# Wide attention layer: operands by head pairs, each head's scores from 64 rows of the array

## The chip, the core and the metric

One core of a Trainium2 chip runs the whole program in one launch. Its engines work beside each other and are ordered by semaphores alone: TensorE (PE, matrix products into PSUM), VectorE (DVE), ScalarE (ACT), GpSimd (POOL), and SyncE with the DMA queues. The metric is the device time of one execution in microseconds; a lower time is better.

## What is computed

Four transformer layers follow each other on 2048 tokens of width 256. Only the second, the wide one, is touched. Its attention has 16 heads of 64 columns over a window of 512 tokens (the 2048 tokens are four batches of 512), with a layer norm on each head's queries and keys:

```python
q = _ln(qkv[:, :, 0].transpose(0, 2, 1, 3), qn_g, qn_b)
k = _ln(qkv[:, :, 1].transpose(0, 2, 1, 3), kn_g, kn_b)
v = qkv[:, :, 2].transpose(0, 2, 1, 3)
scores = jnp.einsum('bhnd,bhmd->bhnm', q, k) / jnp.sqrt(jnp.float32(HD))
attn = jax.nn.softmax(scores, axis=-1)
o = jnp.einsum('bhnm,bhmd->bhnd', attn, v)
```

All of it is float32. A mixture of experts follows in the same layer; the layers before and after (narrow ones, 16 heads of 16 columns) have code of their own.

## The kernel before

Each engine has its own program, written out in order; waits on semaphores tie them together. There is no scheduler: what stands first on an engine runs first. The wide layer is eight passes: for each batch i, twice eight heads (j = 0, 1). A score is worked out twice. The first scores (queries in rows, `first_scores`, L1589) serve only for each query's maximum over its keys, which DVE takes from PSUM (`maxima`, L1454). The negative maxima are split in two 16-bit parts (`m.NEGP`, L1460 and L1461), turned by PE into rows (`turn_maxima`, L1599) and copied by ACT into operand rows (L1333). The second scores (keys in rows, `second_scores`, L1608 and L1610) contain the maximum as one more product, so ACT takes the exponential straight from PSUM (L1341) into `m.PT`. PE then weighs the values (`weigh`, L1625) with the high 16 bits of PT and with a low part, `m.PL`, that DVE makes for one key tile in four and POOL for three (L1275).

Float32 accuracy comes from pairs of 16-bit numbers. ACT writes a head pair's normed and scaled queries and keys, turned by PE (`turn_heads`, L1550), to `m.FT` (`operand`, L1313): 128 rows, the even head in the upper 64, the odd head in the lower. From it DVE builds for each head, in `first_parts` (L1428 to L1433), operands of 128 rows: QS1 holds the high part of q in the head's own 64 rows and its remainder in the other 64, KS1 the high part of k in both, QS2 the high part of q again, and POOL puts the remainder of k into KS2 (`remainder`, L1240). One product of 128 rows with QS1 and KS1 thus gives high times high plus low times high, and one with QS2 and KS2 high times low and, in two of the other rows, the maximum.

```python
dve.tensor_copy(m.QS1[own, h, :], m.FT[own, 0, :]).then_inc(L.s_hi, 1)
dve.tensor_copy(m.KS1[own, h, :], m.FT[own, 1, :]).then_inc(L.s_hi, 1)
dve.wait_ge(L.s_hi, 2 * k + 2)
dve.tensor_copy(m.QS2[own, h, :], m.QS1[own, h, :]).then_inc(L.s_hi2, 1)
dve.tensor_tensor(m.QS1[other, h, :], m.FT[own, 0, :], m.QS1[own, h, :], ALU.subtract).then_inc(L.s_hi2, 1)
dve.tensor_copy(m.KS1[other, h, :], m.KS1[own, h, :]).then_inc(L.s_hi2, 1)
```

Two PSUM banks hold first scores and two hold second scores, used in turn by the tiles of one head. First scores run three heads ahead of second scores (`LEAD`), weighing two heads behind (`LAG`), operands four ahead (`AHEAD`), and PT and PL have three buffers. `m.FT` has one: the next pair's operand waits until DVE and POOL have read it. Between passes come the last two heads' weighing, the projection to the next q, k and v, head norms on DVE, the output projection, two residual adds (L1500), and the operands of the next pass's first heads (`prepare`). In passes with j = 1 DVE also does the next batch's layer norm, in five portions inside the loop over heads (`norm_in`).

## Time and profile before

| what | value |
|---|---|
| runs | 2998.51 us median of 3 (2998.01 to 2999.78) |
| profiled execution, span | 3003.7 us |
| PE busy | 2169.7 us (72%), 16433 products |
| DVE busy | 1897.4 us (63%), 4245 instructions |
| ACT busy | 915.5 us (30%) |
| POOL busy | 1002.6 us (33%) |
| mean granted TensorE clock | 0.777 of full speed |

The profiled execution has no time beside its span, which is 5.2 us above the median of the runs. Busy times are sums over stages with different limits, so a share of the whole span says little of one stage. Products overlap in PE's pipeline: their lengths add up to more than the time they hold PE, and the distance between two starts is the price of one.

### The profile page before, as it was taken

The page shows a single profiled execution, that of the slowest core. Times are in us where ns is not written, and L with a number is a line of the kernel's source. Part 1 is how long each engine was busy: PE and PEld are TensorE (multiplying, and loading weights), DVE is VectorE, ACT ScalarE, POOL GpSimd, SP SyncE. Part 2 cuts the span into 40 slices and gives each one's busy share as a digit, 9 for nine tenths or more (in the row PEclk, how much of TensorE's full clock was granted, in tenths as well). Part 3 has the DMA queues.
Part 4 walks back from the last instruction along what each step waited for, and adds up shares of the span by engine and source line. Part 5 has one row for each costly group of instructions (what it writes and reads, how often), then busy time and mean ns, then how long its engine had stood idle before and what let it go on. Part 6 is the DMA issues. An engine that isn't in the chain of part 4 may idle for free.

```text
span 3003.7 us, 46653 instructions
## 1 busy us (share of the span) xinstructions
PE 2169.7 (72%) x16433; PEld 1366.3 (45%) x16433; DVE 1897.4 (63%) x4245; ACT 915.5 (30%) x1281; POOL 1002.6 (33%) x786
## 2 busy tenths in 40 slices
PE   3677776877587687687687379277877787777876
PEld 2243443434254354354345367154545555454554
DVE  3775758594867867867865442275764747575662
...
GB/s 151 29 26 40 1 64 1 109 1 65 22 1 1 9 1 1 9 1 1 8 1 10 78 122 103 94 42 63 30 33 71 3 109 2 64 14 51 36 29 28
DMA packets 74060, 114.60 MB, mean 38 GB/s; under 512 B 5356, under 2 KB 67180, under 8 KB 69752
## 3 DMA queue, kind: packets, MB, share of 16 engines
...
## 4 chain that ended last, share of the span: by engine, by line
PE 31%; issue 25%; DVE 22%; DMA 8%; POOL 7%; ACT 4%; SPq 3%; DVEq 0%; POOLq 0%; ACTq 0%
DMA KS<-parts 7%; PE PS L1535 4%; POOL PL L949 4%; PE PS L1625 3%; DVE NEG L857 3%; SPq L593 3%; DVE m_NEG L1454 2%; PE PS L1015 2%; PE PS L1947 2%; PE PS L1958 2%; DVE m_QS L1432 2%; POOL QKP L656 2%; PE PS L980 2%; PE PS L1589 2%; PE PS L1043 2%
## 5 line engine op out<-in xcount | busy, mean ns | idle before, releaser
L949 POOL TENSOR_TENSOR PL<-PT 128x512 f16<-128x512 f32 (+2 forms) x320 | 416.7, 1308 | 865.8 <-ACT PT L741 848.8
L857 DVE TENSOR_REDUCE NEG<-PS 128x1 f32<-128x512 f32 (+4 forms) x640 | 369.0, 605 | 206.1 <-PE PS L1015 143.4
L1015 PE MATMUL PS<-KS,QS 96*128 96x512 bf16 (+3 forms) x768 | 315.2, 455 | 238.1 <-DMA KS<-parts 109.6
L741 ACT ACTIVATE PT<-PS 128x1024 f32<-128x1024 f32 (+1 forms) x320 | 285.3, 895 | 405.6 <-PE PS L1043 271.3
L1043 PE MATMUL PS<-QS,KS 98*128 98x512 bf16 (+3 forms) x768 | 272.8, 457 | 57.1 <-ACT QS L732 56.3
L1275 POOL TENSOR_TENSOR m_PL<-m_PT 128x512 f16<-128x512 f32 x192 | 207.5, 1091 | 140.5 <-ACT m_PT L1341 136.1
L1015 PEld LDWEIGHTS PS<-KS,QS 96*128 96x128 bf16 x768 | 81.4, 115 | 347.1 <-DVE NEG L857 169.6
L1589 PE MATMUL PS<-m_KS,m_QS 128*128 128x512 f16 x256 | 122.4, 491 | 160.2 <-DVE m_NEG L1454 129.3
L732 ACT COPY QS<-PS 2x1024 bf16<-2x1024 bf16 x96 | 96.4, 1004 | 414.3 <-PE PS L1029 412.9
L911 DVE TENSOR_TENSOR TMP<-PS,G 128x512 f32<-128x512 f32 x48 | 33.2, 692 | 298.3 <-PE PS L1132 239.9
L1341 ACT ACTIVATE m_PT<-PS 128x512 f32<-128x512 f32 x256 | 150.3, 597 | 224.2 <-PE PS L1610 222.5
L1064 PE MATMUL PS<-VP,PT 128*128 128x34 f16 x2176 | 193.1, 193 | 35.2 <-DVE OSUM L875 24.2
L1064 PEld LDWEIGHTS PS<-VP,PT 128*128 128x128 bf16 x2176 | 166.7, 108 | 94.8 <-issue 47.6
L1535 PE MATMUL PS<-m_wqkv,m_HT 128*128 128x512 f32 x384 | 174.1, 604 | 16.8 <-DVE m_QKN L1419 12.1
L1125 PE MATMUL PS<-OT,w_fc 128*128 128x512 f32 x384 | 173.2, 610 | 13.9 <-ACT OT L752 13.9
L1064 PE MATMUL PS<-VP,PL 128*128 128x34 f16 x2176 | 180.3, 187 | 0.0
L1454 DVE TENSOR_REDUCE m_NEG<-PS 128x1 f32<-128x512 f32 x256 | 165.5, 683 | 16.5 <-PE PS L1589 13.6
L1132 PE MATMUL PS<-w_fc,PT 128*128 128x256 f32 x768 | 169.0, 381 | 9.3 <-ACT PT L758 9.3
L1064 PEld LDWEIGHTS PS<-VP,PL 128*128 128x128 f16 x2176 | 154.2, 109 | 42.7 <-issue 33.7
L949 DVE TENSOR_TENSOR PL<-PT 128x512 f16<-128x512 f32 (+1 forms) x192 | 137.8, 718 | 41.4 <-ACT PT L741 38.7
L1132 PEld LDWEIGHTS PS<-w_fc,PT 128*128 128x128 f32 x768 | 144.9, 190 | 38.5 <-ACT PT L758 19.3
L1625 PEld LDWEIGHTS PS<-m_VP,m_PT 128*128 128x128 bf16 x2048 | 136.3, 99 | 55.6 <-issue 15.5
...
## 6 DMA issues: line engine op xcount, KB each, us to landing
...
```

Source lines behind the costliest of these rows:

```text
L741: act.activation(n.PT[:, h % PB, b0:b0 + wd], PS[:, bank:bank + 2, :].rearrange("p a b -> p (a b)")[:, 0:wd], ACT.Exp, scale=L.scale).then ...
L857: dve.tensor_reduce(n.NEG[:, j, t0:t0 + nt], PS[:, k % 2, 0:nt * keys].rearrange("p (a b) -> p a b", b=keys), AX.X, ALU.max, negate=True). ...
L949: eng.tensor_tensor(n.PL[:, h % PB, c0:c1], n.PT[:, h % PB, c0:c1], high(n.PT, h)[:, c0:c1], ALU.subtract)\
L1015: mm = pe.matmul(PS[:, k % 2, col:col + nk], n.QS[0:KROWS, h, t * P:(t + 1) * P], n.KS[0:KROWS, h, k0:k0 + nk], start=True, stop=not L.causal)
L1043: mm = pe.matmul(out, n.KS[:, h, kt * P:(kt + 1) * P], n.QS[:, h, q0:q0 + nq], start=True, stop=not L.causal)
L1064: mm = pe.matmul(PS[:, 6, c0:c0 + 2 * VW], weights[:, a:a + P], n.VP[:, k, h, :, :].rearrange("p s d -> p (s d)"), start=k == ks[0] and pa ...
L1132: mm = pe.matmul(PS[:, 6 + t // 2, (t % 2) * D:(t % 2 + 1) * D], n.GT[:, c, t * P:(t + 1) * P], w.fc2[:, c, :], start=c == 0, stop=c == HC ...
L1275: eng.tensor_tensor(n.PL[:, h % PB, b0:b0 + wd], n.PT[:, h % PB, b0:b0 + wd], high(n.PT, h)[:, b0:b0 + wd], ALU.subtract).then_inc(s_ready, 1)
L1454: dve.tensor_reduce(m.NEG[:, h % 2, s:s + 1], PS[:, s % 2, :], AX.X, ALU.max, negate=True)\
L1535: mm = pe.matmul(PS[:, 3 * (t % 2) + a, :], m.HT[:, c, t * P:(t + 1) * P], m.wqkv[:, c, c0:c0 + WHC], start=c == 0, stop=c == C2 - 1)
L1589: pe.matmul(PS[:, s % 2, :], m.QS1[:, h, s * P:(s + 1) * P], m.KS1[:, h, :], start=True, stop=True).then_inc(L.s_a_full, 1)
L1625: mm = pe.matmul(PS[:, 6, t * WVW:(t + 1) * WVW], weights[:, a:a + P], m.VP[:, v, s, h, :], start=s + part + v == 0, stop=(s, part, v) == ...
```

## The change

Operands are kept per head pair, as ACT writes them: QH and KH (high parts, two DVE casts of all 128 rows) and QL and KL (remainders, two POOL subtractions). A product takes one head's 64 rows of such an operand; the even head's uses the upper 64 rows of the array, the odd head's the lower. First scores are high times high alone. Second scores are three products (high by high, high by low, low by high), and a fourth of 64 rows brings the maximum, from QN and a constant KN. A step is one tile of both heads of a pair: bank e belongs to head e, and all loops go by steps of pairs, first scores six steps ahead (`A_LEAD`), weighing a pair behind. PT and PL have four buffers.

```diff
--- before.py
+++ after.py
@@ -332,15 +331,18 @@
...
-                m.QS1 = sb("m_QS1", [P, WH, T], F16, within=s1)
-                m.KS1 = sb("m_KS1", [P, WH, T], F16, within=s1)
-                m.QS2 = sb("m_QS2", [P, WH, T], F16, within=s1)
-                m.KS2 = sb("m_KS2", [P, WH, T], F16, within=s1)
+                m.QH = sb("m_QH", [P, WP, T], F16, within=s1)
+                m.QL = sb("m_QL", [P, WP, T], F16, within=s1)
+                m.KH = sb("m_KH", [P, WP, T], F16, within=s1)
+                m.KL = sb("m_KL", [P, WP, T], F16, within=s1)
...
+                m.QN = sb("m_QN", [P, WP, T], F16, within=s1)
+                m.KN = sb("m_KN", [P, P], F16, within=s1)
...
-                m.PT = sb("m_PT", [P, PB, TT * T], within=s1)
-                m.PL = sb("m_PL", [P, PB, TT * T], F16, within=s1)
+                m.PT = sb("m_PT", [P, WPB, TT * T], within=s1)
+                m.PL = sb("m_PL", [P, WPB, TT * T], F16, within=s1)
...
@@ -1143,6 +1149,9 @@
...
+WP = WH // 2
+WPB = 4
+A_LEAD = 6
...
@@ -1231,31 +1237,30 @@
...
+    def remainders(i, j, p):
+
+        pair = i * PAIRS + j * WP + p
+        for a, (high_part, low_part) in enumerate(((m.QH, m.QL), (m.KH, m.KL))):
+            pool.wait_ge(L.s_hi, 2 * pair + a + 1)
+            pool.tensor_tensor(low_part[:, p, :], m.FT[:, a, :], high_part[:, p, :], ALU.subtract)\
+                .then_inc(L.s_ops, 1)
...
+            for p in range(WP):
+                if p + 2 < WP:
+                    remainders(i, j, p + 2)
+                for s in LOW_POOL:
+                    for e in (0, 1):
+                        wide_low_part(pool, g, L, i, j, p, e, s, L.s_lo_pool)
...
@@ -1325,23 +1328,22 @@
...
+            for p in range(WP):
+                pair = i * PAIRS + j * WP + p
+                act.wait_ge(L.s_neg_rows_psum, pair + 1)
+                for e in (0, 1):
+                    act.copy(m.QN[NEG_ROWS[e], p, :], PS[:, 7, :].bitcast(F16)[NEG_ROWS[e], 0:T])\
+                        .then_inc(L.s_neg_rows, 1)
...
+                    for e in (0, 1):
+                        h = 2 * p + e
+                        if h >= WPB and s == 0:
+                            act.wait_ge(L.s_pv_done, i * HEADS + j * WH + h - WPB + 1)
+                        act.wait_ge(L.s_b_full, pair * 2 * TT + 2 * s + e + 1)
+                        act.activation(m.PT[:, h % WPB, s * T:(s + 1) * T], PS[:, 2 + e, :], ACT.Exp,
+                                       scale=L.scale).then_inc(L.s_b_free, 1)
+                    if s == 0 and p + 2 < WP:
+                        operand(i, j, p + 2)
...
@@ -1421,21 +1423,17 @@
...
-    def first_parts(i, j, h):
...
-        dve.wait_ge(L.s_ft, 2 * (i * PAIRS + (j * WH + h) // 2) + 2)
-        dve.tensor_copy(m.QS1[own, h, :], m.FT[own, 0, :]).then_inc(L.s_hi, 1)
-        dve.tensor_copy(m.KS1[own, h, :], m.FT[own, 1, :]).then_inc(L.s_hi, 1)
-        dve.wait_ge(L.s_hi, 2 * k + 2)
-        dve.tensor_copy(m.QS2[own, h, :], m.QS1[own, h, :]).then_inc(L.s_hi2, 1)
-        dve.tensor_tensor(m.QS1[other, h, :], m.FT[own, 0, :], m.QS1[own, h, :], ALU.subtract).then_inc(L.s_hi2, 1)
-        dve.tensor_copy(m.KS1[other, h, :], m.KS1[own, h, :]).then_inc(L.s_hi2, 1)
+    def high_parts(i, j, p):
+
+        pair = i * PAIRS + j * WP + p
+        for a, part in enumerate((m.QH, m.KH)):
+            dve.wait_ge(L.s_ft, 2 * pair + a + 1)
+            dve.tensor_copy(part[:, p, :], m.FT[:, a, :]).then_inc(L.s_hi, 1)
...
+        for p in (0, 1):
+            high_parts(i, j, p)
...
@@ -1444,19 +1442,19 @@
...
+            def maxima(step):
+                p, t = divmod(step, TT)
+                pair = i * PAIRS + j * WP + p
+                if t == 0 and p > 0:
+                    dve.wait_ge(L.s_neg_parts, pair)
+                for e in (0, 1):
+                    dve.wait_ge(L.s_a_full, pair * 2 * TT + 2 * t + e + 1)
+                    dve.tensor_reduce(m.NEG[:, e, t:t + 1], PS[:, e, :], AX.X, ALU.max, negate=True)\
...
+                if t == TT - 1:
+                    dve.wait_ge(L.s_a_free, 2 + (pair + 1) * 2 * TT)
+                    if p > 0:
+                        dve.wait_ge(L.s_neg_rows_psum, pair)
...
@@ -1470,24 +1468,22 @@
...
-            maxima(0)
-            first_parts(i, j, 2)
-            maxima(1)
-            first_parts(i, j, 3)
-            maxima(2)
-            for h in range(WH):
-                if h + AHEAD < WH:
-                    first_parts(i, j, h + AHEAD)
-                if h + LEAD < WH:
-                    maxima(h + LEAD, range(TT // 2))
-                wide_low_parts(dve, g, L, i, j, h, LOW_DVE, L.s_lo_dve)
-                if h + LEAD < WH:
-                    maxima(h + LEAD, range(TT // 2, TT))
-                if h >= LAG:
-                    outputs(h - LAG)
-                if 2 <= h < 7 and j == 1 and not last:
-                    norm_in(i + 1, [h - 2])
...
+            for step in range(A_LEAD):
+                maxima(step)
+            for p in range(WP):
+                for q in range(TT):
+                    if p * TT + q + A_LEAD < WP * TT:
+                        maxima(p * TT + q + A_LEAD)
+                    if q == 0:
+                        for e in (0, 1):
+                            wide_low_part(dve, g, L, i, j, p, e, LOW_DVE[0], L.s_lo_dve)
+                        if p + 2 < WP:
+                            high_parts(i, j, p + 2)
+                    if p > 0 and q % 2 == 1:
+                        outputs(2 * p - 2 + q // 2)
+                    if p > 0 and j == 1 and not last and p * TT + q < TT + 5:
+                        norm_in(i + 1, [p * TT + q - TT])
...
@@ -1579,48 +1575,57 @@
...
+            def first_scores(step):
+                p, t = divmod(step, TT)
+                pair = i * PAIRS + j * WP + p
+                if t == 0:
+                    pe.wait_ge(L.s_hi, 2 * pair + 2)
+                for e in (0, 1):
+                    pe.wait_ge(L.s_a_free, pair * 2 * TT + 2 * t + e + 1)
+                    pe.matmul(PS[:, e, :], m.QH[OWN[e], p, t * P:(t + 1) * P], m.KH[OWN[e], p, :],
...
-            def second_scores(h, s):
-                if s == 0 and h % 2 == 0:
-                    pe.wait_ge(L.s_neg_rows, 2 * (i * PAIRS + j * WH // 2 + h // 2) + 2)
-                if h > 0 or s >= 2:
-                    pe.wait_ge(L.s_b_free, i * HEADS * TT + (j * WH + h) * TT + s - 1)
-                pe.matmul(PS[:, 2 + s % 2, :], m.KS1[:, h, s * P:(s + 1) * P], m.QS1[:, h, :],
-                          start=True, stop=False)
-                pe.matmul(PS[:, 2 + s % 2, :], m.KS2[:, h, s * P:(s + 1) * P], m.QS2[:, h, :],
-                          start=False, stop=True).then_inc(L.s_b_full, 1)
+            def second_scores(p, s):
+                pair = i * PAIRS + j * WP + p
+                if s == 0:
+                    pe.wait_ge(L.s_ops, 1 + 2 * pair + 2)
+                    pe.wait_ge(L.s_neg_rows, 2 * pair + 2)
+                keys = slice(s * P, (s + 1) * P)
+                for e in (0, 1):
+                    if p > 0 or s > 0:
+                        pe.wait_ge(L.s_b_free, pair * 2 * TT + 2 * s + e - 1)
+                    pe.matmul(PS[:, 2 + e, :], m.KH[OWN[e], p, keys], m.QH[OWN[e], p, :], start=True, stop=False)
+                for e in (0, 1):
+                    pe.matmul(PS[:, 2 + e, :], m.KH[OWN[e], p, keys], m.QL[OWN[e], p, :], start=False, stop=False)
+                for e in (0, 1):
+                    pe.matmul(PS[:, 2 + e, :], m.KL[OWN[e], p, keys], m.QH[OWN[e], p, :], start=False, stop=False)
+                for e in (0, 1):
+                    pe.matmul(PS[:, 2 + e, :], m.KN[OWN[e], :], m.QN[OWN[e], p, :], start=False, stop=True)\
+                        .then_inc(L.s_b_full, 1)
 
...
@@ -1631,25 +1636,23 @@
...
-            first_scores(0, range(TT))
-            first_scores(1, range(TT))
-            turn_heads(i, j, AHEAD // 2)
-            first_scores(2, range(TT // 2))
+            for step in range(TT):
+                first_scores(step)
+            turn_heads(i, j, 2)
+            for step in range(TT, A_LEAD):
+                first_scores(step)
             turn_maxima(0)
-            first_scores(2, range(TT // 2, TT))
-            for h in range(WH):
+            for p in range(WP):
                 for q in range(TT):
-                    if h + LEAD < WH:
-                        first_scores(h + LEAD, [q])
-                    second_scores(h, q)
-                    if h >= LAG and q > 0:
-                        weigh(h - LAG, [q - 1])
-                    if q == 1 and h % 2 == 1 and h + 1 < WH:
-                        turn_maxima(h + 1)
-                if h >= LAG:
-                    weigh(h - LAG, [TT - 1])
-                if h % 2 == 1 and h + AHEAD + 1 < WH:
-                    turn_heads(i, j, (h + AHEAD + 1) // 2)
+                    if p * TT + q + A_LEAD < WP * TT:
+                        first_scores(p * TT + q + A_LEAD)
+                    second_scores(p, q)
+                    if p > 0:
...
```

The order of PE's instructions in the loop, once weighing has begun, before (L1625 weighs, the `x2` are its two value parts):

```order
L1588 REGISTER_ALU
L1589 MATMUL PS<-m_KS,m_QS 128x512
L1608 MATMUL PS<-m_QS,m_KS 128x512
L1610 MATMUL PS<-m_QS,m_KS 128x512
L1625 MATMUL PS<-m_VP,m_PT 128x65 x2
L1625 MATMUL PS<-m_VP,m_PL 128x65 x2
L1625 MATMUL PS<-m_VP,m_PT 128x65 x2
L1625 MATMUL PS<-m_VP,m_PL 128x65 x2
```

and after (L1630 weighs):

```order
L1584 REGISTER_ALU
L1585 MATMUL PS<-m_KH,m_QH 128x512
L1584 REGISTER_ALU
L1585 MATMUL PS<-m_KH,m_QH 128x512
L1608 MATMUL PS<-m_QH,m_KH 128x512 x2
L1610 MATMUL PS<-m_QL,m_KH 128x512 x2
L1612 MATMUL PS<-m_QH,m_KL 128x512 x2
L1614 MATMUL PS<-m_QN,m_KN 128x512 x2
L1630 MATMUL PS<-m_VP,m_PT 128x65 x2
L1630 MATMUL PS<-m_VP,m_PL 128x65 x2
```

Between two stretches of weighing there stood three products of 128 rows for one head; now there are ten of 64 rows, alternating between the heads of a pair.

The order on DVE from one step of maxima to the next, early in a pass's loop, before:

```order
L1453 REGISTER_ALU
L1454 TENSOR_REDUCE m_NEG<-PS 128x1
L1457 REGISTER_ALU
L1460 TENSOR_SCALAR m_NEGP<-m_NEG 128x8
L564 REGISTER_ALU
L1461 SCALAR_TENSOR_TENSOR m_NEGP<-m_NEG,m_NEGP 128x8
L1428 CAST m_QS<-m_FT 64x512
L1429 CAST m_KS<-m_FT 64x512
L1430 ISA
L1431 COPY m_QS<-m_QS 64x512
L1432 TENSOR_TENSOR m_QS<-m_FT,m_QS 64x512
L1433 COPY m_KS<-m_KS 64x512
```

and after:

```order
L1451 REGISTER_ALU
L1452 TENSOR_REDUCE m_NEG<-PS 128x1
L1279 TENSOR_TENSOR m_PL<-m_PT 128x512 x2
L1430 ISA
L1431 CAST m_QH<-m_FT 128x512
L1430 REGISTER_ALU
L1431 CAST m_KH<-m_FT 128x512
L1451 REGISTER_ALU
L1452 TENSOR_REDUCE m_NEG<-PS 128x1
L1451 REGISTER_ALU
L1452 TENSOR_REDUCE m_NEG<-PS 128x1
L1455 ISA
```

The five operand instructions that stood there once a head are two casts once a pair; both low parts of the pair now stand ahead of them, and the next maxima behind them.

On DVE at the end of a pass's preparation stood, for each of two heads:

```order
L1419 TENSOR_TENSOR m_QKN<-PS,m_NS 128x512 x2
L1428 CAST m_QS<-m_FT 64x512
L1429 CAST m_KS<-m_FT 64x512
L1431 COPY m_QS<-m_QS 64x512
L1432 TENSOR_TENSOR m_QS<-m_FT,m_QS 64x512
L1433 COPY m_KS<-m_KS 64x512
```

and now, for the first two pairs:

```order
L1421 TENSOR_TENSOR m_QKN<-PS,m_NS 128x512 x2
L1431 CAST m_QH<-m_FT 128x512
L1431 CAST m_KH<-m_FT 128x512
L1431 CAST m_QH<-m_FT 128x512
L1431 CAST m_KH<-m_FT 128x512
```

The casts of the second pair there stand ahead of the two residual adds and read an operand that ACT writes only after POOL has read the first pair's.

## Rows read from the trace of the kernel before

**Rows 1.** The page's first line.
```profile
span 3003.7 us, 46653 instructions
```

**Rows 2.** Busy us (instructions) of each engine by stretch, clock; last row next pass.
```profile
core 0: us, PE busy (x) PEld busy (x) DVE busy (x) ACT busy (x) POOL busy (x), PEclk, DMA share, GB/s
1006.50:1020.70 14.20, 8.53 (x29) 3.38 (x30) 13.19 (x24) 3.74 (x5) 2.51 (x2) 0.63 0.11 38
1020.70:1058.00 37.30, 25.26 (x279) 14.14 (x277) 32.11 (x58) 15.80 (x26) 20.60 (x19) 0.87 0.01 1
1058.00:1070.20 12.20, 11.28 (x219) 7.99 (x218) 3.70 (x8) 7.99 (x14) 8.69 (x9) 1.00 0.01 2
1070.20:1080.70 10.50, 9.69 (x151) 6.61 (x148) 1.26 (x5) 1.13 (x3) 1.25 (x2) 1.00 0.01 3
1080.70:1108.00 27.30, 23.62 (x82) 13.17 (x82) 21.03 (x62) 10.59 (x20) 4.49 (x4) 1.00 0.00 0
1108.00:1115.40 7.40, 3.23 (x20) 2.66 (x18) 6.85 (x12) 1.45 (x2) 2.51 (x2) 1.00 0.00 0
1129.30:1183.80 54.50, 39.56 (x494) 23.29 (x493) 44.74 (x91) 23.73 (x40) 29.64 (x27) 0.84 0.01 1
```

**Rows 3.** DVE groups, 1006.5 to 1058: count | busy us, mean ns | idle.
```profile
L1454 DVE TENSOR_REDUCE m_NEG<-PS 128x1 f32<-128x512 f32 x32 | 20.7, 683 | 2.0 <-PE PS L1589 1.7
L1432 DVE TENSOR_TENSOR m_QS<-m_FT,m_QS 64x512 f16<-64x512 f32 x6 | 9.2, 1528 | 0.2
L1433 DVE COPY m_KS<-m_KS 64x512 f16<-64x512 f16 x6 | 3.4, 562 | 0.0
L1428 DVE CAST m_QS<-m_FT 64x512 f16<-64x512 f32 x6 | 2.5, 420 | 2.8 <-ACT m_FT L1313 2.7
L1429 DVE CAST m_KS<-m_FT 64x512 f16<-64x512 f32 x6 | 2.5, 416 | 0.0
L1431 DVE COPY m_QS<-m_QS 64x512 f16<-64x512 f16 x6 | 1.7, 288 | 0.2
```

**Rows 4.** PE's waits in the same stretch: total us, times, longest.
```profile
PE PS L1589 <- DVE m_NEG L1454: 14.9, 11, 3.9
```

**Rows 5.** Three lines over the whole span: ns min/median/max, first and last start.
```profile
L800 DVE CAST QKP<-QKF x48: 417/426/1381, 39.7 to 2833.1; 128x512 bf16<-128x512 f32 x48
L656 POOL TENSOR_TENSOR QKP<-QKF,QKP x48: 1204/1298/1336, 49.8 to 2840.9; 128x512 bf16<-128x512 f32 x48
L1275 POOL TENSOR_TENSOR m_PL<-m_PT x192: 1033/1040/1549, 797.0 to 1631.4; 128x512 f16<-128x512 f32 x192
```

**Rows 6.** Timeline of PE around transposes of the maxima: start, us, instruction.
```profile
1058.92 0.23 PE L1625 MATMUL PS<-m_VP,m_PT 128*128 128x65 f16 x2
1058.98 0.23 PE L1625 MATMUL PS<-m_VP,m_PL 128*128 128x65 f16 x2
1059.14 0.40 PE L1599 MATMUL PS<-identh,m_NEGP 128*2 128x128 f16 x8
1059.47 0.39 PE L1608 MATMUL PS<-m_QS,m_KS 128*128 128x512 f16 x1
1059.69 0.38 PE L1610 MATMUL PS<-m_QS,m_KS 128*128 128x512 f16 x1
```

**Rows 7.** Timeline of PE in a narrow layer, same transposes.
```profile
113.97 0.61 PE L1029 MATMUL PS<-identb,NEGP 128*2 128x128 bf16 x8 [1.31 <-DVE NEGP L866]
```

**Rows 8.** Timeline of ACT: exponentials, row copies, and one operand.
```profile
1060.11 0.60 ACT L1341 ACTIVATE m_PT<-PS 128x512 f32<-128x512 f32 x1 [0.83 <-PE PS L1610]
1061.64 1.18 ACT L1333 COPY m_QS<-PS 2x512 f16<-2x512 f16 x2
1067.17 1.08 ACT L1341 ACTIVATE m_PT<-PS 128x512 f32<-128x512 f32 x2 [0.80 <-PE PS L1610]
...
1113.79 1.45 ACT L1313 ACTIVATE m_FT<-PS,m_cols 128x512 f32<-128x512 f32 x2 [5.79 <-DVE m_KS L1433]
```

**Rows 9.** One line of the second scores: ns min/median/max.
```profile
L1608 PE MATMUL PS<-m_QS,m_KS x256: 377/379/634, 794.4 to 1629.8; 128*128 128x512 f16 x128
```

**Rows 10.** Timeline of PE: the turn of a head pair.
```profile
1014.25 1.92 PE L1550 MATMUL PS<-ident,m_QKN 128*128 128x128 f32 x8
```

More of the change, by code:

```diff
@@ L181, in wide_semaphores @@
     L.s_hi = sem("w_hi")
-    L.s_hi2 = sem("w_hi2")
     L.s_ops = sem("w_ops")
@@ L953, in high, with upper @@
 def high(PT, h):
-    return PT[:, h % PB, :].bitcast(BF16).rearrange("p (n two) -> p n two", two=2)[:, :, 1]
+    return upper(PT[:, h % PB, :])
+def upper(x):
+    return x.bitcast(BF16).rearrange("p (n two) -> p n two", two=2)[:, :, 1]
 def modulation(pe, g, L):
@@ L1214, in wide_pool @@
     m = g.m
-    pool.memset(m.QS2[:, :, :], 0.0).then_inc(L.s_ones, 1)
-    pool.memset(m.KS2[:, :, :], 0.0).then_inc(L.s_ones, 1)
+    pool.memset(m.QN[:, :, :], 0.0).then_inc(L.s_ones, 1)
+    pool.memset(m.KN[:, :], 0.0).then_inc(L.s_ones, 1)
     pool.wait_ge(L.s_ones, 2)
-    for odd in (0, 1):
-        pool.memset(m.KS2[NEG_ROWS[odd], :, :].rearrange("r (p two) t -> r p two t", two=2)[:, :, odd, :], NEG_UNIT)\
-            .then_inc(L.s_ones, 1)
-        pool.wait_ge(L.s_ones, 3 + odd)
+    for e in (0, 1):
+        pool.memset(m.KN[NEG_ROWS[e], :], NEG_UNIT).then_inc(L.s_ones, 1)
+        pool.wait_ge(L.s_ones, 3 + e)
     for v, fill in ((0, 1.0), (1, 0.0)):
@@ L1232, in values @@
                 .then_inc(L.s_vp, 1)
-    def remainder(i, j, h):
-        k, own = i * HEADS + j * WH + h, OWN[h % 2]
-        pool.wait_ge(L.s_lo_pool, 1 + len(LOW_POOL) * (i * HEADS + j * WH + max(0, h - AHEAD)))
-        pool.wait_ge(L.s_ops, 1 + k)
-        pool.wait_ge(L.s_hi, 2 * k + 2)
-        pool.tensor_tensor(m.KS2[own, h, :], m.FT[own, 1, :], m.KS1[own, h, :], ALU.subtract).then_inc(L.s_ops, 1)
+    def remainders(i, j, p):
[4 more added lines that the diff above has]
+                .then_inc(L.s_ops, 1)
     def prepare(i, j):
         values(i, j)
-        for h in (0, 1):
-            remainder(i, j, h)
+        for p in (0, 1):
+            remainders(i, j, p)
     prepare(0, 0)
@@ L1251, in body @@
         for j in (0, 1):
-            for h in range(2, AHEAD):
-                remainder(i, j, h)
-            for h in range(WH):
-                if h + AHEAD < WH:
-                    remainder(i, j, h + AHEAD)
-                pool.wait_ge(L.s_ops, 1 + i * HEADS + j * WH + min(WH, h + AHEAD + 1))
-                wide_low_parts(pool, g, L, i, j, h, LOW_POOL, L.s_lo_pool)
+            for p in range(WP):
[4 more added lines that the diff above has]
+                        wide_low_part(pool, g, L, i, j, p, e, s, L.s_lo_pool)
             if j == 0:
@@ L1385, in wide_vector @@
     dve.sem_inc(L.s_o_free, 1)
-    for s in (L.s_resid, L.s_lo_pool, L.s_ops, L.s_hi2):
+    for s in (L.s_resid, L.s_lo_pool, L.s_ops):
         dve.sem_inc(s, 1)
@@ L1598, in turn_maxima @@
+            def turn_maxima(p):
+                pair = i * PAIRS + j * WP + p
+                pe.wait_ge(L.s_neg_parts, pair + 1)
+                if p > 0:
+                    pe.wait_ge(L.s_neg_rows, 2 * pair)
+                for e in (0, 1):
                     for t in range(TT):
-                        mm = pe.transpose(PS[:, 7, :].bitcast(F16)[NEG_ROWS[a], t * P:(t + 1) * P], m.NEGP[:, a, t, :],
+                        mm = pe.transpose(PS[:, 7, :].bitcast(F16)[NEG_ROWS[e], t * P:(t + 1) * P], m.NEGP[:, e, t, :],
```

89 lines of the change are left out of this document (24 added, 65 removed).

## Prediction

> **What bounds the kernel now.** I read the page's head first: a span of 3003.7 us [rows 1], with no engine busy for all of it, so the question belongs to the stage that the change touches, the wide layer. It is eight passes (four batches, two halves of eight heads). Next I cut one j = 0 pass at its turning points and asked for the busy time of each engine in each piece [rows 2]. In order: until the first second scores (14.2 us) DVE is busy 13.19; until the last maximum (37.3) DVE 32.11 and PE only 25.26; then 12.2 in which DVE has nothing left and PE is busy 11.28; then 10.5 in which the last two heads are weighed around a projection. After that come 27.3 us of norms and projection that the change leaves alone, and 7.4 us for the next pass's first operands, with DVE busy 6.85. So for 59 of the 109 us that the six pieces make, the pass goes at DVE's pace. The groups of DVE's instructions in 51.5 of these us [rows 3] show on what: 20.7 us of maxima, and 9.2 + 3.4 + 2.5 + 2.5 + 1.7 = 19.3 us of operand copies for six heads, 3.21 us a head. PE's waits there say the same [rows 4]: 14.9 us for DVE's maxima.
>
> **What goes and what comes.** On DVE five instructions per head go. Two casts per pair come, 128x512 from f32 to 16 bits. The same cast stands in another layer at a median of 0.43 us, and the 64-row ones here took 0.42 [rows 3, 5], so rows are free: 0.86 a pair, 0.43 a head. DVE is given 2.78 us on each of 64 heads, 178 us. That isn't the gain, since another limit comes first. On POOL two 128-row remainders a pair (1.30 each [rows 5]) replace two 64-row ones of like length; the low parts stay 6 a pair of 1.04. ACT's work is the same. The large memsets ahead of the layer shrink; they run beside the first projection, so I count nothing. The fourth PT/PL buffer only loosens a wait.
>
> On PE a step now holds both heads. Counted in array slots of 512 columns, before and after: first scores 2, then 1 if the two halves run side by side; second scores 4, then 4. Do they run side by side? No row shows 64-row products. The nearest: the eight transposes of the maxima go to two column groups of the array here, and span 0.40 us [rows 6], of which 0.22 is the length of one; the last starts 0.18 after the first, 26 ns apart. In a narrow layer the same eight, all in one column group, span 0.61 [rows 7]: 56 ns apart. Two parts of the array thus work at once for outputs; I take that for rows too, and price its failure below. From below: no overlap at all.
>
> Each step also changes the array's shape twice, 64-row products to 128-row weighing and back. Around those transposes [rows 6] a product starts 0.13 us after the previous weighing product instead of 0.03, and 0.15 after the last transpose instead of 0.056: 0.10 each, 0.20 a step. The Trainium skill (TensorEngine Tiling (Array Packing), Key Properties) says that changing the tiling mode drains the engine. Read as waiting out a product's whole tail, 0.38 - 0.22 = 0.16 by the same rows, that would be 0.32 a step and 17 us more over the eight passes; the rows showed 0.10, so the sum takes 0.10 and the other is a rival.
>
> **The new pace.** At full clock a step costs PE 0.22 (first scores) + 4 x 0.22 + 32 weighing products x 0.03 + 0.20 = 2.26 us [rows 6]. The loop with ACT is as long: product start to exponential 0.42, two exponentials 1.08, a hand-over 0.05, and three more product pairs 0.66 make 2.2 [rows 6, 8], because both PSUM banks of a step now wait for both of its exponentials. DVE, six steps ahead by then, has ten steps of maxima left (20 x 0.65 = 13 us) and about as much of small work for 36 us; POOL (6 x 1.04 + 2 x 1.30)/4 = 2.2. From the first second scores to the last exponential:
> 16 x 2.26 = 36.2; at three pair seams ACT's two row copies (1.18 [rows 8]) lie between the last exponential and the next products, the cycle becomes 3.7, +1.45 each, 4.3; in pairs 0 and 1 DVE sits behind both exponentials, ACT's operand (1.45 [rows 8]) and its casts before the next maxima, and PE's first scores two steps on wait: +0.85 each, 1.7; the ends (1.5 out, 1.6 in) cancel. That is 42.1. Two more for steps at the lower of PE's two clocks, 1.2 against 2.4 GHz (a mean of 0.63 was granted ahead of this stretch [rows 2]; a product takes 0.63 us there against 0.38 [rows 9]) and 1 for DVE's casts held up while POOL reads: the narrow layer's cast took from 0.42 up to 1.38 [rows 5]. In all 45.1, against 37.3 + 12.2 = 49.5: **-4.4**.
> The fill, now 14.2: first product 0.5, eight maxima 5.2, then the turn of pair 2, issued on PE from 4.8 and 1.92 long at the lower clock [rows 10], holds the next first scores to 7.4, four maxima to 10.0 with the transposes done beside the last, ACT's copies to 11.1: 11.2, **-3.0** (bounds -2 to -4).
> First operands, now 7.4: casts (one held by POOL's remainder), remainders 2 x 1.30, operand 1.45, casts, two residual adds 1.3: about 6.5, **-0.9** (-0.4 to -1.4). The 10.5 at the end: **-0.2**. What is late next is ACT's and PE's ping-pong, not DVE.
> A j = 0 pass gains 8.5. A j = 1 pass, whose same stretch takes 54.5 with the next norm's work on DVE [rows 2], gains 2 more since DVE now has room. Five at 8.5 (the last j = 1 has no norm ahead) and three at 10.5 give 74; the first pass, where nothing but one pair's casts precedes the first scores, about 1.5 more: 75.5. The span is 5.2 us above the runs' median of 2998.5; I carry the difference over unscaled: **2923 us**.
>
> **Rivals.** *Serial halves (slower).* If the 64-row products run one after the other, first scores cost 0.22 more and second scores 0.88: 0.4 more a step in pair 0, 1.1 in six steps, 0.65 in the last six, 12.1 a pass. Five passes at +3.6 and three at +1.6: +23, 3020. It decides once less than a fifth of the second half is hidden (9.4 gained of 12.1). For it: no row of row halves. Against: rows 6 and 7.
> *Late DVE.* All of DVE's twelve casts and low parts of a pass in the loop, each held half a POOL instruction (0.5 us) and all on the path: 6 instead of 2.7 us, and +0.7 at the operands: 4 a pass, 32 in all, 2955. For it: POOL does the same work in less time, and DVE's casts run up to 1.38. Against: the casts in this loop took 0.42 throughout (2.5 us for six [rows 3]).
> *Costlier switches*, the whole tail each: +17, 2940.
> *No ill effects:* full clock, no held casts, the low ends of fill and operands: 5 x 13 + 3 x 16 = 113 less, 2885.
> By the page TensorE: Matmul & The Clock Gate, Part 3 (same skill), four row tiles gave 3.07 times one; at that efficiency, my estimate, a pair would cost 0.28, 42 us more than in my sum; no row here shows it.
>
> **Chances.** As forecast, or with costlier switches, 0.55 + 0.07 (2890 to 2950); late DVE 0.15 (2945 to 2985); serial 0.13 (2990 to 3045); no ill effects 0.10 (2870 to 2890). The likeliest case's own range is 2890 to 2950. The range from 2875 to 2985 leaves out serial and some of the far low end. About 0.2% (6 us) is what a measurement can tell from no change: faster 0.85, same 0.05, slower 0.10 (most of serial).
>
> **What would show it.** The two products of a pair starting a few tens of ns apart and pairs 0.22 apart; steps of 2.2 to 2.5 us between second scores; casts x64 at 0.43 to 0.6; DVE no longer over 60% busy between first and last second scores, PE over 80%; the fill near 11. Wrong: products of a pair 0.22 apart; steps of 3.3; PE waiting for maxima in every step.

## The result and the profile after

The changed kernel takes 2968.57 us (median of 4 runs, 2967.81 to 2977.51), the kernel before 2999.15 in the same session (4 runs, 2998.01 to 3000.78): a ratio of 0.990, 95% interval 0.9884 to 0.9917, or 30.6 us less where 75.5 were forecast. The profiled execution of after took 2967.81 us, so its rows need no correction.

```profile
span 2966.0 us, 47218 instructions
```

The third pass (j = 0) at the same turning points as [rows 2] (fill, loop from the first second scores to the last exponential, last weighing, what the change leaves alone, next first operands), and the loop of the pass behind it (j = 1):

```profile
core 0: us, PE busy (x) PEld busy (x) DVE busy (x) ACT busy (x) POOL busy (x), PEclk, DMA share, GB/s
998.40:1010.00 11.60, 9.15 (x30) 3.19 (x31) 8.87 (x16) 1.15 (x2) 0.00 (x0) 0.54 0.14 47
1010.00:1058.40 48.40, 38.63 (x562) 21.75 (x562) 28.79 (x47) 23.25 (x42) 27.29 (x27) 0.90 0.01 2
1058.40:1068.70 10.30, 9.40 (x146) 6.32 (x143) 1.21 (x4) 1.11 (x3) 1.65 (x2) 1.00 0.01 2
1068.70:1095.50 26.80, 23.12 (x81) 12.73 (x80) 21.09 (x63) 10.02 (x20) 4.50 (x4) 1.00 0.00 1
1095.50:1103.20 7.70, 3.87 (x23) 3.24 (x21) 4.58 (x6) 2.07 (x3) 4.62 (x4) 0.91 0.00 0
1114.90:1169.80 54.90, 42.46 (x562) 24.24 (x562) 34.51 (x73) 23.25 (x42) 27.44 (x27) 0.84 0.01 2
```

The fill fell as forecast, 14.2 to 11.6. The loop, 49.5 before, is 48.4 instead of the 45.1 forecast, and the j = 1 loop stayed where it was, 54.5 and 54.9. So most of the gain was lost inside the loop. PE is 80% busy there and VectorE 59%, which looks as foretold; the groups of VectorE and the waits of PE in the same 48.4 us say otherwise (compare [rows 3, 4]):

```profile
L1452 DVE TENSOR_REDUCE m_NEG<-PS 128x1 f32<-128x512 f32 x19 | 12.2, 682 | 1.4 <-PE PS L1585 1.3
L1279 DVE TENSOR_TENSOR m_PL<-m_PT 128x512 f16<-128x512 f32 x8 | 5.2, 688 | 8.6 <-ACT m_PT L1343 8.6
L1459 DVE SCALAR_TENSOR_TENSOR m_NEGP<-m_NEG,m_NEGP 128x8 f16<-128x8 f32 x3 | 2.9, 959 | 0.1
L1458 DVE TENSOR_SCALAR m_NEGP<-m_NEG 128x8 f16<-128x8 f32 x3 | 2.8, 944 | 0.1
L1431 DVE CAST m_KH<-m_FT 128x512 f16<-128x512 f32 x2 | 2.6, 1324 | 0.4 <-ACT m_FT L1316 0.4
L1431 DVE CAST m_QH<-m_FT 128x512 f16<-128x512 f32 x2 | 0.8, 420 | 0.0
```
```profile
PE PS L1608 <- ACT m_QN L1335: 4.6, 4, 1.5
PE PS L1585 <- DVE m_NEG L1452: 2.7, 3, 1.4
PE PS L1630 <- DVE m_ON L1467: 2.7, 2, 1.4
```

Two pieces of NEGP (the negative maxima, split), 8 columns wide, take 1.9 us together, and of two equal casts one takes 0.42 and the other 1.32. PE waits for three things in turn: row copies at the pair seams, maxima, and, new, `outputs` (the division that empties the bank into which PE weighs). The timeline of VectorE over the second and third step of the second pair shows why, with the PE product behind it:

```profile
1025.89 1.29 DVE L1279 TENSOR_TENSOR m_PL<-m_PT 128x512 f16<-128x512 f32 x2 [2.12 <-ACT m_PT L1343]
1027.10 0.42 DVE L1431 CAST m_QH<-m_FT 128x512 f16<-128x512 f32 x1
1027.71 1.33 DVE L1431 CAST m_KH<-m_FT 128x512 f16<-128x512 f32 x1 [0.20 <-ACT m_FT L1316]
1028.96 1.27 DVE L1452 TENSOR_REDUCE m_NEG<-PS 128x1 f32<-128x512 f32 x2
1030.27 1.03 DVE L1458 TENSOR_SCALAR m_NEGP<-m_NEG 128x8 f16<-128x8 f32 x1
1031.33 0.96 DVE L1459 SCALAR_TENSOR_TENSOR m_NEGP<-m_NEG,m_NEGP 128x8 f16<-128x8 f32 x1
1032.21 0.17 DVE L1466 RECIPROCAL m_RS<-PS 128x4 f32<-128x4 f32 x1
1032.41 0.42 DVE L1467 TENSOR_TENSOR m_ON<-PS,m_RS 128x256 f32<-128x256 f32 x1
```
```profile
1032.97 0.20 PE L1630 MATMUL PS<-m_VP,m_PT 128*128 128x65 f16 x1 [1.43 <-DVE m_ON L1467]
```

VectorE idled 2.12 us for an exponential and then had ten instructions nearly without a gap, for two of which PE waited: the maxima stand behind low parts and casts, the division behind NEGP. GpSimd shows the rest: a remainder runs beside the long cast, and a low part, which ends at 1031.27, beside the first piece of NEGP, which ends at 1031.30.

```profile
1027.60 1.16 POOL L1245 TENSOR_TENSOR m_QL<-m_FT,m_QH 128x512 f16<-128x512 f32 x1 [3.06 <-DVE m_QH L1431]
1030.23 1.04 POOL L1279 TENSOR_TENSOR m_PL<-m_PT 128x512 f16<-128x512 f32 x1
```

PE itself does what was forecast: the two products of a pair start together and pairs 0.22 apart (start, length, count).

```profile
1030.30 0.60 PE L1608 MATMUL PS<-m_QH,m_KH 64*128 64x512 f16 x2
1030.52 0.59 PE L1610 MATMUL PS<-m_QL,m_KH 64*128 64x512 f16 x2
1030.74 0.59 PE L1612 MATMUL PS<-m_QH,m_KL 64*128 64x512 f16 x2
1030.95 0.59 PE L1614 MATMUL PS<-m_QN,m_KN 64*128 64x512 f16 x2
```

The sixteen steps of this loop, each from the start of its second scores to the next step's (the last to the end of the last exponential), worked out from the starts of L1608, four steps a pair:

```
changed kernel      2.55 4.38 3.81 3.43 | 2.28 3.83 3.99 3.94 | 2.27 2.03 3.53 3.91 | 2.04 2.20 2.06 2.16 = 48.4
```

Where nothing waits a step takes 2.03 to 2.28, the forecast's 2.26. The 2.55 is the first, at TensorE's lower clock (1.2 GHz, 0.50 granted), which lasted over the second step and most of the third as well, beside the waits in them (columns as above):

```profile
1010.00:1019.90 9.90, 8.24 (x32) 2.59 (x33) 7.47 (x11) 4.53 (x8) 4.65 (x5) 0.50 0.01 2
1019.90:1058.40 38.50, 30.40 (x532) 19.16 (x530) 21.32 (x37) 18.71 (x35) 22.64 (x23) 1.00 0.01 2
```

Second steps of the first two pairs, third steps of three pairs and fourth steps (the seams) are long.

### The profile page after: what moved, and what is told of

Read it like the earlier page. It is cut to its first block, busy times and chain, and to the rows that moved or that the text cites. A ratio compares the mean times of both kernels' runs of the same rounds, so it can differ in the third digit from the quotient of the medians.

```text
span 2966.0 us, 47218 instructions
## 1 busy us (share of the span) xinstructions
PE 2183.2 (74%) x16945; PEld 1355.3 (46%) x16945; DVE 1775.9 (60%) x3989; ACT 901.1 (30%) x1281; POOL 975.8 (33%) x786
## 3 DMA queue, kind: packets, MB, share of 16 engines
q8 instruction: 140, 2.29, 0.3%
## 4 chain that ended last, share of the span: by engine, by line
PE 34%; issue 25%; DVE 17%; DMA 8%; POOL 7%; ACT 5%; SPq 3%; DVEq 0%; POOLq 0%; ACTq 0%
DMA KS<-parts 7%; PE PS L1531 4%; POOL PL L951 4%; PE PS L1630 4%; DVE NEG L859 3%; SPq L595 3%; PE PS L1021 2%; PE PS L1950 2%; PE PS L1961 2%; PE PS L1565 2%; PE PS L1585 2%; POOL QKP L658 2%; DVE m_NEG L1452 2%; PE PS L986 2%; PE PS L1035 1%
## 5 line engine op out<-in xcount | busy, mean ns | idle before, releaser
L1279 POOL TENSOR_TENSOR m_PL<-m_PT 128x512 f16<-128x512 f32 x192 | 195.6, 1041 | 124.4 <-ACT m_PT L1343 124.2
L1343 ACT ACTIVATE m_PT<-PS 128x512 f32<-128x512 f32 x256 | 139.1, 596 | 213.1 <-PE PS L1614 213.0
L1630 PE MATMUL PS<-m_VP,m_PT 128*128 128x65 f16 x2048 | 141.6, 197 | 31.2 <-DVE m_ON L1467 30.2
L1630 PEld LDWEIGHTS PS<-m_VP,m_PT 128*128 128x128 bf16 x2048 | 127.4, 99 | 80.7 <-issue 39.8
```

The costliest lines, as they stand in the source:

```text
L1279: eng.tensor_tensor(n.PL[:, h % WPB, c], n.PT[:, h % WPB, c], upper(n.PT[:, h % WPB, :])[:, c], ALU.subtract)\
L1630: mm = pe.matmul(PS[:, 6, t * WVW:(t + 1) * WVW], weights[:, a:a + P], m.VP[:, v, s, h, :], start=s + part + v == 0, stop=(s, part, v) == ...
```

## The experiments

Theory A: PE waits for VectorE's queue, whose order counts although VectorE is 59% busy, and some of whose instructions are held by GpSimd. Theory B: PE's 64-row products and shape switches set the pace. Theory C: the ping-pong of ACT and PE and the row copies at the seams do. The table gives each kernel's median of 4 runs, its ratio to the kernel before, and the loop (as above, from starts): the mean over the five passes without a norm and the three with one.

| kernel | us | ratio (95%) | loop, no norm | loop, norm |
|---|---|---|---|---|
| changed | 2968.57 | 0.9884 to 0.9917 | 48.5 | 55.2 |
| e1_outputs_first | 2946.16 | 0.9804 to 0.9837 | 47.0 | 50.2 |
| e2_maxima_first | 2934.11 | 0.9759 to 0.9792 | 44.2 | 48.8 |
| e3_both_orders | 2929.35 | 0.9744 to 0.9777 | 44.5 | 47.6 |
| e4_heads_apart | 2977.96 | 0.9909 to 0.9943 | 49.3 | 54.4 |
| e5_norm_late | 2969.96 | 0.9868 to 0.9914 | 49.2 | 49.3 |
| e6_turn_early | 2955.28 | 0.9818 to 0.9860 | 46.5 | 53.5 |
| e8_both_casts | 2953.15 | 0.9816 to 0.9858 | 46.7 | 53.9 |
| e9_gpsimd_idle | 2942.69 | 0.9777 to 0.9815 | 46.2 | 51.0 |
| e7_all | 2918.60 | 0.9694 to 0.9744 | 42.6 | 42.7 |
| e10_norm_mid | 2906.69 | 0.9667 to 0.9710 | 42.6 | 45.4 |
| e11_lows_early | 2914.30 | 0.9687 to 0.9730 | 42.1 | 49.0 |

**The order on VectorE.** In e1, e2 and e3 the end of `maxima` that makes NEGP is a function of its own, `neg_parts`, and the loop's lines are moved. e1:

```diff
                     if p > 0 and q % 2 == 1:
                         outputs(2 * p - 2 + q // 2)
+                    if p * TT + q + A_LEAD < WP * TT:
+                        neg_parts(p * TT + q + A_LEAD)
```

> VectorE divides the finished head (outputs) before it makes the two small NEGP pieces of the next pair, instead of after them. Theory A, VectorE's queue order is what PE waits for although VectorE is only 59% busy: in the second and third pair PE no longer stands 1.9 and 1.4 us in front of the weighing products, so the loop from the first second scores to the last exponential falls from 48.4 to about 45.5 us, and the time from 2968 to about 2945. Theory B, PE's own 64-row products and shape switches set the pace: no change, 2968. Theory C, the ping-pong of ACT and PE over the two banks and the row copies at the pair seams set it: no change, 2968.

2946.16, A's number, in part by luck: without a norm the loop fell to 47.0 and not to 45.5, and two thirds of the gain are in the three passes with a norm, which A didn't tell apart. The third step of the third pair went from 3.53 to 2.22, that of the second only from 3.99 to 3.46, and PE's wait for `outputs` is gone from the loop's list of waits.

e2:

```diff
-                    if q == 0:
-                        for e in (0, 1):
-                            wide_low_part(dve, g, L, i, j, p, e, LOW_DVE[0], L.s_lo_dve)
+                    if q == 1:
                         if p + 2 < WP:
                             high_parts(i, j, p + 2)
+                    if p * TT + q + A_LEAD < WP * TT:
+                        neg_parts(p * TT + q + A_LEAD)
+                    if q == 2:
+                        for e in (0, 1):
+                            wide_low_part(dve, g, L, i, j, p, e, LOW_DVE[0], L.s_lo_dve)
```

> The two low parts of VectorE move from the first step of a pair to the third, and the two casts behind the second step's maxima, so that no maximum stands behind them. Theory A: the second step of the first two pairs, 4.38 and 4.04 us between its neighbours' first second scores, falls to about 2.3 to 2.6; the loop to about 44.5 us and the time to about 2938. Theories B and C: no change, 2968.

2934.11. B and C are out as the whole story: not one product, copy or exponential was touched. The second step of the second pair fell from 3.82 to 2.51 (first pass), as A said; that of the first pair only from 4.38 to 3.44. The third step of the third pair, which e1 had shortened, is at 2.22 here too, with the division still behind NEGP.

e3 has both: casts, divisions and NEGP in this order in the second step, low parts in the third.

> Both orders of VectorE together, nothing else: the casts behind the second step's maxima, the low parts in the third step, the divisions ahead of NEGP. If the two waits are separate, their gains add: 22 and 34 us below 2968, 2912. If taking one away uncovers the other's neighbour (NEGP and the low parts then stand ahead of the third step's maxima), half of the smaller gain is lost: 2923.

2929.35: the gains don't add, and less is left than either number said. Without a norm the loop is no shorter than e2's (44.5 and 44.2 in the mean; e3's holds one pass of 46.8, 15.1 us of it at the lower TensorE clock, and the best passes take 43.5 in both). What e1 gained in the third pair's third step e2 had already; of the second pair's, 3.79 in e2, 0.5 went. And the order has a price in e2 and e3 alike, in the low parts that moved. Grouped over the whole span (count, busy, mean ns), e3 has

```profile
L1279 DVE TENSOR_TENSOR m_PL<-m_PT 128x512 f16<-128x512 f32 x64 | 80.1, 1290 | 0.0
L1279 POOL TENSOR_TENSOR m_PL<-m_PT 128x512 f16<-128x512 f32 x192 | 218.3, 1165 | 63.6 <-ACT m_PT L1343 63.6
```

against 688 ns on VectorE and 1041 on GpSimd in the changed kernel (e2: 1278 and 1163). In the third step the two engines are at their low parts together, and both get longer.

**What holds VectorE's small instructions.** In e8 GpSimd waits for both casts, in e9 its low parts are cut to two columns (and PE weighs the upper halves in their place, so that its work has the same shapes). That GpSimd's low parts are also done earlier in e9 is no rival: PE waited for none of them in the changed kernel's wide layer.

```diff
-        for a, (high_part, low_part) in enumerate(((m.QH, m.QL), (m.KH, m.KL))):
-            pool.wait_ge(L.s_hi, 2 * pair + a + 1)
+        pool.wait_ge(L.s_hi, 2 * pair + 2)
+        for a, (high_part, low_part) in enumerate(((m.QH, m.QL), (m.KH, m.KL))):
```

> GpSimd starts a pair's two remainders only when both casts are done, so that the second cast doesn't run beside the first remainder. If it is GpSimd's read that makes the second cast 1.32 us instead of 0.42, the second cast takes 0.42 in all pairs, the second step of the first two pairs falls by 0.9 us each and the first operands by up to 0.9: 1.8 to 2.7 us a pass, 2946 to 2953. If the second cast is long for its own sake (its source has just been written by ACT), its length stays and the time stays at 2968 or rises by the later remainders.

```diff
-    c = slice(L.b_base[s], L.b_base[s] + L.b_width[s])
+    c = slice(L.b_base[s], L.b_base[s] + (2 if s in LOW_POOL else L.b_width[s]))
...
+                        top, low = upper(m.PT[:, h % WPB, :]), m.PL[:, h % WPB, :]
+                        for part, weights in enumerate((top, top if s in LOW_POOL else low)):
```

> GpSimd's low parts are cut to two columns, and the weighing takes the upper halves in their place (same shapes on PE; the output is then not the reference's). Theory A with held instructions: the two NEGP pieces, 2.0 us together in three of four pairs, take 0.4 to 0.6 everywhere, PE's wait for outputs in the second and third pair falls by 1.4 us each and the third step of the first pair by about 1: 3.5 to 4.5 us a pass, 2932 to 2940. If the NEGP pieces are long by themselves, they stay at 2.0 and the time at 2968.

The groups over the whole span: of the changed kernel,

```profile
L1431 DVE CAST m_KH<-m_FT 128x512 f16<-128x512 f32 x32 | 41.4, 1293 | 7.1 <-ACT m_FT L1316 7.1
L1458 DVE TENSOR_SCALAR m_NEGP<-m_NEG 128x8 f16<-128x8 f32 x32 | 22.0, 689 | 1.1
L1459 DVE SCALAR_TENSOR_TENSOR m_NEGP<-m_NEG,m_NEGP 128x8 f16<-128x8 f32 x32 | 22.0, 688 | 1.1
```

of e8,

```profile
L1431 DVE CAST m_KH<-m_FT 128x512 f16<-128x512 f32 x32 | 13.7, 427 | 7.1 <-ACT m_FT L1316 7.1
```

and of e9.

```profile
L1458 DVE TENSOR_SCALAR m_NEGP<-m_NEG 128x8 f16<-128x8 f32 x32 | 5.6, 176 | 1.1
L1459 DVE SCALAR_TENSOR_TENSOR m_NEGP<-m_NEG,m_NEGP 128x8 f16<-128x8 f32 x32 | 5.6, 174 | 1.8 <-DVE m_NEGP L1458 0.8
```

Both times the length went where theory A said, with the VectorE instruction itself unchanged: a cast from 1.29 to 0.43 us, the pieces of NEGP from 0.69 each to 0.18. The times followed: 2953.15, with the second steps of the first two pairs at 3.49 and 2.93 instead of 4.38 and 3.83, and 2942.69, 3 us outside its bounds, with the third steps of the second and third pair at 2.50 and 2.22. That of the first, which was to fall by about 1, took 3.77 to 4.55 in the eight passes, as before the edit (3.79 to 4.54). The means of the changed kernel mix two kinds: pieces of NEGP that ran beside GpSimd's work took 0.43 to 1.03, the others 0.17. In the kernel before the same two pieces took

```profile
L1460 DVE TENSOR_SCALAR m_NEGP<-m_NEG 128x8 f16<-128x8 f32 x32 | 11.0, 343 | 1.1
L1461 DVE SCALAR_TENSOR_TENSOR m_NEGP<-m_NEG,m_NEGP 128x8 f16<-128x8 f32 x32 | 9.4, 294 | 1.1
```

so the new order doubled them by moving them to where GpSimd reads. The Trainium skill (SBUF — State Buffer, the section "SBUF: two separate sides") says that VectorE and GpSimd share a pair of ports that one of them holds for its whole instruction, against VectorE operations in a mode that uses both ports or with two operands in SBUF. The trace agrees: every group named here reads SBUF alone, while the maxima, which read PSUM, stayed at 682 to 685 ns beside the same GpSimd work.

**The two halves of the array.** e4 lists a step's second scores by head.

```diff
+                    o, own = PS[:, 2 + e, :], OWN[e]
+                    pe.matmul(o, m.KH[own, p, keys], m.QH[own, p, :], start=True, stop=False)
+                    pe.matmul(o, m.KH[own, p, keys], m.QL[own, p, :], start=False, stop=False)
+                    pe.matmul(o, m.KL[own, p, keys], m.QH[own, p, :], start=False, stop=False)
+                    pe.matmul(o, m.KN[own, :], m.QN[own, p, :], start=False, stop=True).then_inc(L.s_b_full, 1)
```

> The eight 64-row products of a step in the order of heads: four of the lower rows, then four of the upper rows, instead of in pairs. If two halves overlap only where neighbours in PE's queue use different rows, each group of four now runs one after the other and a step has 8 slots of 0.22 us instead of 4: +0.88 us of PE in each of 16 steps, hidden in the eight steps that wait for VectorE or ACT, so +7 to +10 us a pass, and a time of 3025 to 3050. If the two halves have run one after the other anyway, no change, 2968. If PE runs ahead to the other half by itself, no change either, and the starts still lie 0.22 us apart per pair.

The third case. Four products of one head stand ahead of four of the other in the code, and still each starts with its counterpart, in 120 of the 128 steps:

```profile
1025.72 0.40 PE L1609 MATMUL PS<-m_QH,m_KH 64*128 64x512 f16 x2
1025.94 0.40 PE L1610 MATMUL PS<-m_QL,m_KH 64*128 64x512 f16 x2
1026.15 0.40 PE L1611 MATMUL PS<-m_QH,m_KL 64*128 64x512 f16 x2
1026.37 0.39 PE L1612 MATMUL PS<-m_QN,m_KN 64*128 64x512 f16 x2
```

Its interval overlaps the changed kernel's, and its loops agree within the scatter of the passes. The Trainium skill (TensorE: Matmul & The Clock Gate, Part 3, The mechanism) says that PE pulls the loading of weights for another row group ahead of products in flight, and that the products themselves keep the program's order. In these rows they don't: the second head's products start 8 to 19 ns after their counterparts, three of them ahead of products that the code lists before them, and the measurement decides.

**The seams.** e6:

```diff
+                    if q == TT - 1 and p + 1 < WP:
+                        turn_maxima(p + 1)
                     second_scores(p, q)
...
-                if p + 1 < WP:
-                    turn_maxima(p + 1)
...
+                if p == 0:
+                    neg_rows(i, j, 0)
                 for s in range(TT):
+                    if s == TT - 1 and p + 1 < WP:
+                        neg_rows(i, j, p + 1)
```

(`neg_rows` holds ACT's two copies.)

> The transposes of the next pair's maxima come ahead of the last step's second scores instead of behind its weighing, and ACT's two row copies ahead of that step's exponentials. Theory C (seams): the three seams of 3.63, 4.13 and 3.91 us fall to about 2.3 to 2.6, 4 to 4.5 us a pass, and the time to about 2933. Theory A: VectorE is as late as before, so that part of this is given back to its waits: 2 to 3 us a pass, about 2948. Theory B: no change, 2968.

The fourth steps fell to 1.98, 2.29 and 2.05 (third pass), all that C wanted, but the third steps rose from 3.81 to 4.43, 3.99 to 4.44 and 3.53 to 3.86. 2955.28: a part of it was given back to VectorE, as A said. Whether more than A said can't be told: its 2948 lies among the four executions, 2947.13 to 2963.43, and the steps are from the slowest of them.

**The norm of the j = 1 passes, and all together.** e5 moves the five portions from steps 4 to 8 to steps 10 to 14.

```diff
-                    if p > 0 and j == 1 and not last and p * TT + q < TT + 5:
-                        norm_in(i + 1, [p * TT + q - TT])
+                    if j == 1 and not last and 10 <= p * TT + q < 15:
+                        norm_in(i + 1, [p * TT + q - 10])
```

> The five portions of the next batch's norm on VectorE move from steps 4 to 8 of a j = 1 pass to steps 10 to 14, where VectorE has few maxima left or none. Theory A, PE waits for VectorE's queue: the loop of the three passes with a norm, 54.9 to 55.8 us, falls to that of the passes without one, 48.4 to 49, so 19 us in all, 2949. Rival: the norm is paid wherever it stands, because its last portions then delay the divisions of the last heads and the projection behind the loop: no change, 2968.

The rival holds: the loops with a norm fell by 5.9 us, and the stretch from the last exponential to the last weighing product grew from 12.6 to 17.4 (from end to end). PE's wait there, in the fourth pass:

```profile
PE PS L1637 <- DVE m_ON L1471: 3.7, 1, 3.7
```

e7 joins e3, e5, e6 and e8; VectorE's loop is then

```python
...                                   # the step's maxima
if q == 1:
    if p + 2 < WP:
        high_parts(i, j, p + 2)
if p > 0 and q % 2 == 1:
    outputs(2 * p - 2 + q // 2)
if p * TT + q + A_LEAD < WP * TT:
    neg_parts(p * TT + q + A_LEAD)
if q == 2:
    for e in (0, 1):
        wide_low_part(dve, g, L, i, j, p, e, LOW_DVE[0], L.s_lo_dve)
...                                   # the norm's portion
```

> The casts behind the maxima, the divisions ahead of NEGP, VectorE's low parts in the third step, the turn of the maxima and the row copies ahead of the last step, the norm in steps 10 to 14, and GpSimd behind both casts, together. Theory A with C: nearly every step is at PE's own 2.05 to 2.55 us, the loop at 37 to 39 us in every pass instead of 48.4 and 54.9, and the time at 2865 to 2880. Theory B (PE at its limit, a better order only moves the wait): 2930, what the single edits gave best.

2918.60: neither. The loops came down to 42.6 in every pass, but 18.5 us now lie behind the loops with a norm, and in the first two pairs third and fourth steps still take 3.0 to 4.1 and 2.2 to 3.5. B's 2930 is undercut. e10 has the norm in steps 8 to 12:

```diff
-                    if j == 1 and not last and 10 <= p * TT + q < 15:
-                        norm_in(i + 1, [p * TT + q - 10])
+                    if j == 1 and not last and 8 <= p * TT + q < 13:
+                        norm_in(i + 1, [p * TT + q - 8])
```

> As the kernel with all edits, with the five portions of the norm in steps 8 to 12 instead of 10 to 14. There the j = 1 loops were down to 42.4 us, but the stretch behind them, to the last weighing, had grown from 12.6 to 18.5, since VectorE finished the norm some 5 us after PE's loop. Theory A (the portions cost nothing in a step in which VectorE would wait, and 2 steps earlier they are done in time): the stretch back at 12.6 to 13.5, the loops at 42 to 43.5, 15 to 18 us less in all, 2900 to 2904. Rival (the norm's 6 us are paid in one place or the other): the loops up to 47, no change, 2918.

2906.69, near A: the stretch behind the loop is back at 12.7 to 13.0, and the loop pays half, 45.4. This is the fastest kernel of the study, 3.1% below the kernel before. Its steps in the third pass, with e7's fourth:

```
e10, third pass     2.55 2.59 3.01 3.52 | 2.71 2.51 4.14 3.40 | 2.27 2.03 2.55 2.05 | 2.45 2.04 2.22 2.16 = 42.2
e7, fourth pass     2.55 2.76 4.14 2.21 | 2.71 2.51 4.14 3.39 | 2.27 2.03 2.55 2.05 | 2.65 2.04 2.22 2.16 = 42.4
```

e11 puts the low parts of e10 back into the first step, behind its maxima.

```diff
-                    if q == 2:
+                    if q == 0:
                         for e in (0, 1):
                             wide_low_part(dve, g, L, i, j, p, e, LOW_DVE[0], L.s_lo_dve)
```

> As the kernel before this one, with VectorE's two low parts back in a pair's first step, behind that step's maxima, where GpSimd isn't yet at its own low parts. Theory A (VectorE and GpSimd hold each other): a low part of VectorE takes 0.69 us again instead of 1.25 and one of GpSimd 1.04 instead of 1.17, and the third and fourth steps of the first two pairs, 3.0 to 4.1 and 3.4 us, fall by 0.7 to 1 each, while the second step rises by some 0.6: 1.5 to 2.5 us a pass, 12 to 20 us below the kernel before this one, 2883 to 2890. Rival (what counts is only what stands ahead of a maximum): the second steps rise to 3.4 to 3.8 as in the changed kernel, which takes all of it back, 2900 to 2908.

Neither. The lengths went as A said (0.73 us on VectorE, 1.04 on GpSimd), the loops without a norm gained 0.5, but those with one lost 3.6: in the last pair the norm's last portion, at 4.27 us for four instructions that GpSimd's low parts held, stood ahead of a division for which PE waited 3.5 us (fourth pass; 2.3 in e10).

## Why the prediction failed where it did

- **Products of 64 rows side by side, 0.22 a pair; two switches of 0.10; steps of 2.26.** Right: pairs 0.22 apart, free steps of 2.03 to 2.28. The rivals of serial halves and costlier switches fall. (The latter's own price, 0.12 us in 128 steps, adds up to 15 us, not 17.)
- **Fill, -3.0.** Near: 11.6 against 11.2.
- **First operands, -0.9.** Wrong by 1.2: 7.7 after 7.4, mostly because the second cast of each pair meets GpSimd's remainder of the first; in e8, with both casts at 0.43, the same stretch took 6.7 to 6.9 (of this, in the j = 0 passes, the fill took 1 us back).
- **The loop, -4.4.** This is the step that failed: "What is late next is ACT's and PE's ping-pong, not DVE", drawn from VectorE's total (ten steps of maxima and about as much of small work for 36 us). The sum of work was about right (28.8 us in 48.4), the order wasn't looked at. Of the 45 us that the forecast missed, about 17 are in the five loops without a norm (48.5 against 45.1), 21 in the three with one (55.2 against 48.1) and 8 in the first operands. With 2.15 for a free step the 48.4 us divide into 16 x 2.15 = 34.4, 0.4 for the first step, 3.9 for the two long second steps (forecast 1.7, and 1 for held casts), 4.9 for three long third steps (forecast nothing), and 4.8 for the seams (forecast 4.3); the forecast's 36.2 for free steps was generous by 1.8. What the lower clock cost (2 in the forecast) can't be told from these sums: it lasted 9.9 us, and most of that lies in the first pair's long second and third steps. Of the 4.9, e9 took 2.8, from the second and third pair, by ending NEGP's hold: two small instructions, 1.9 us beside GpSimd instead of 0.35, ahead of a division. These shares can't be added up by cause: e1 and e2, which left the hold, brought the third pair's step to the same 2.22. Most of the rest is the first pair's third step, of whose 3.8 us 2.9 ran at the lower clock. With VectorE's order, GpSimd's wait, the seams and the norm changed, and the products as forecast, e10 takes 2906.69, below the forecast's 2923: PE's pace was not what stood in the way.
- **Late DVE** was the right rival in kind and too small: it priced casts and low parts at 32 us in all, and gave 2955. Its terms weren't those that came: the low parts were not held (688 ns) and of the casts only each pair's second was, and it left out NEGP and the order. The kernel before had a sign of such holds. Its remainder on VectorE, priced by its mean in the prediction, took 0.69 at best and 1.53 as a rule (ns min/median/max):

```profile
L1432 DVE TENSOR_TENSOR m_QS<-m_FT,m_QS x64: 685/1529/1533, 776.1 to 1605.3; 64x512 f16<-64x512 f32 x64
```

- **j = 1 passes, 2 us more.** Wrong: 54.5 before, 54.9 after (fourth pass). The norm's portions stood in the steps that were short of VectorE already; moved, they cost nothing in the loop and 5 us behind it.
- **What would show it.** PE at 80% and VectorE at 59% met the marks within a point, and PE still waited for VectorE; as a test these shares were worth nothing. The mark that did fail with its cause was the casts', 0.43 to 0.6: half of them took 1.29.

Left open: the first pair's third and fourth steps, in which the next first scores, the turn of the fourth pair's heads on PE and the seam meet. They trade time from pass to pass (3.01 and 3.52 in the third pass of e10, 4.15 and 2.19 in the second), and the trade goes with TensorE's clock. The third step of the second pass, and then of the third (the granted clock is the third number from the end, 0.66 and 1.00):

```profile
896.80:900.90 4.10, 4.10 (x28) 2.04 (x25) 3.98 (x5) 1.40 (x3) 4.10 (x4) 0.66 0.00 0
1000.40:1003.40 3.00, 3.00 (x30) 1.59 (x29) 2.88 (x4) 1.20 (x3) 3.00 (x4) 1.00 0.00 0
```

The four steps of the pair add up to 11.7 us in both, and no run took clock and waits apart. Between 995 and 1040 us of e10, in the third pass, PE still waits 3.3 us for maxima and 1.8 for GpSimd's low parts.
